# Inverse norms and the augmentation row from one set of spreading matmuls

### Which function is being tuned?

```python
# L0
xn = xn / jnp.maximum(jnp.linalg.norm(xn, axis=1, keepdims=True), 1e-12)
yn = yn / jnp.maximum(jnp.linalg.norm(yn, axis=1, keepdims=True), 1e-12)
inner = jnp.einsum('bcn,bcm->bnm', xn, yn)
x_sq = jnp.sum(xn * xn, axis=1)[:, :, None]
y_sq = jnp.sum(yn * yn, axis=1)[:, None, :]
dist = x_sq - 2.0 * inner + y_sq + rel_pos
_, nn_idx = jax.lax.top_k(-dist, K)
# L2, for each window
nrm = jnp.maximum(jnp.linalg.norm(nodes, axis=-1, keepdims=True), 1e-12)
xn = nodes / nrm
sq = jnp.sum(xn * xn, axis=-1, keepdims=True)
dist = sq - 2.0 * jnp.einsum('bnc,bmc->bnm', xn, xn) + sq.transpose(0, 2, 1)
_, idx = jax.lax.top_k(-dist, k)
```

### What was edited?

The matmul with ones over all nodes goes, in L0 and in L2. VectorE takes the reciprocal right after the clamp, and ScalarE takes the root of it, written 48 times side by side into a new tile of 112 x 4 x 65; the 65th column holds the Relu of the sums, which gives 1 or 0. The spreading matmuls use that tile as weights and so put out the inverse norms on 48 partitions and the row on partition 64, from where ScalarE copies it to the augmented matrices. The steps of L2's norms go from five to four, the order strings of all engines are new, and the tile of ones shrinks to one column. Besides the lines shown, SyncE's order of window index steps differs.

```diff
@@ TensorE, L0
-                pe.matmul(bank[:, 0:n], ones[0:C, :], squares[:, 0:n], start=True, stop=True).then_inc(
-                    S["ss_summed"], 1)
+                last.then_inc(S["ss_summed"], 1)
 
             def l0_unit(i):
                 n, _, _, _, _, _ = unit(i)
-                pe.wait_ge(S["n_rec"], i + 1)
+                pe.wait_ge(S["n_left"], i + 1)
+                pe.wait_ge(S["n_root"], i + 1)
                 for j in range(n // COLS):
-                    last = pe.matmul(unit_bank(i)[0:C, j * COLS:(j + 1) * COLS],
-                                     norm[i % 2][:, j:j + 1].to_broadcast([COLS, C]), ident[0:COLS, 0:COLS],
-                                     start=True, stop=True)
+                    last = pe.matmul(unit_bank(i)[0:65, j * COLS:(j + 1) * COLS], lift[i % 2][:, j, :],
+                                     ident[0:COLS, 0:COLS], start=True, stop=True)
@@ TensorE, L2
                     else:
                         pe.wait_ge(S["wn_ready"], s)
+                        pe.wait_ge(S["w_rows"], 2 * s)
...
-                    pe.matmul(bk[0][:, 0:SW], ones[0:C, :], wsq[:, :], start=True, stop=True).then_inc(
-                        S["wss_summed"], 1)
...
-                        last = pe.matmul(bk[0][0:C, n * COLS:(n + 1) * COLS],
-                                         wnorm[:, n:n + 1].to_broadcast([COLS, C]), ident[0:COLS, 0:COLS],
-                                         start=True, stop=True)
+                        last = pe.matmul(bk[0][0:65, n * COLS:(n + 1) * COLS], lift[0][:, n, :],
+                                         ident[0:COLS, 0:COLS], start=True, stop=True)
@@ ScalarE, L0
+                act.activation(lift[i % 2][:, :, 64], unit_bank(i)[0:COLS, SW:SW + PER], ACT.Relu, scale=-1.0 / TINY,
+                               bias=ones[0:COLS, 0:1]).then_inc(S["n_left"], 1)
+                act.wait_ge(S["n_rec"], i + 1)
+                act.activation(lift[i % 2][:, :, 0:C], each(norm[i % 2]), ACT.Sqrt).then_inc(S["n_root"], 1)
...
+                act.wait_ge(S["spread_done"], i + 1)
+                act.activation(buf[row:row + 1, at], unit_bank(i)[64:65, 0:n], ACT.Copy).then_inc(S["row_ready"], 1)
@@ ScalarE, L2
+                    act.activation(lift[0][:, :, 64], bk[0][0:COLS, SW:SW + PER], ACT.Relu, scale=-1.0 / TINY,
+                                   bias=ones[0:COLS, 0:1]).then_inc(S["w_left"], 1)
+                    act.wait_ge(S["w_rec"], s + 1)
+                    act.activation(lift[0][:, :, 0:C], each(wnorm), ACT.Sqrt).then_inc(S["w_root"], 1)
...
-                    act.wait_ge(S["w_clamped"], s + 1)
+                    act.wait_ge(S["w_spread"], s + 1)
                     for buf, row in ((wa[s % 2], 96), (wb[s % 2], 64)):
-                        act.activation(flat(buf[row:row + 1, :, :]), bk[0][row:row + 1, 0:SW], ACT.Relu,
-                                       scale=-1.0 / TINY, bias=ones[row:row + 1, 0:1]).then_inc(S["w_rows"], 1)
+                        act.activation(flat(buf[row:row + 1, :, :]), bk[0][64:65, 0:SW], ACT.Copy).then_inc(
+                            S["w_rows"], 1)
@@ VectorE, L0 (L2 alike)
                 dve.tensor_scalar(norm[i % 2][:, :], unit_bank(i)[0:COLS, SW:SW + PER], TINY, None, ALU.max).then_inc(
                     S["n_clamped"], 1)
+                dve.wait_ge(S["n_clamped"], i + 1)
+                dve.reciprocal(norm[i % 2][:, :], norm[i % 2][:, :]).then_inc(S["n_rec"], 1)
```

More of the change, by code:

```diff
@@ L38 @@
 GATE_STEPS = 4
-NODE_STEPS = 5
+NODE_STEPS = 4
 TABLE_STEPS = 5
@@ L85 @@
     "hx_summed", "hx_ready", "sq_ready", "ss_summed", "y_half", "y4_ready", "y_ready", "ytr_summed", "yt_ready",
-    "n_clamped", "n_rec", "spread_done", "unit_ready", "row_ready", "n_root", "scored", "topk", "gmax_ready", "msg_summed", "msg_stored",
+    "n_clamped", "n_left", "n_rec", "spread_done", "unit_ready", "row_ready", "n_root", "scored", "topk", "gmax_ready", "msg_summed", "msg_stored",
     "gc_summed", "gc_act", "fc2_summed", "fc2_out", "smap_ready", "f1_summed", "f1_act", "f2_summed", "f2_out",
@@ L110 @@
     "U": ("L0", counted(("sums", UNITS))),
-    "V": ("L0", [x for i in range(UNITS) for x in (("recip", i), ("unit", i))]),
+    "V": ("L0", counted(("unit", UNITS))),
     "P": ("L0", counted(("pooled", 1))),
@@ L141 @@
     "SP": (
-        "HP103K3I6K3I12K5I6KI6K9I6H17K"),
+        "HP103K3I6K3I6K2I6K4I6K3I6K6I6H17K"),
     "PE": (
-        "eae2HebUeUHaeHVHUVebVaeHUbVUaUHVbVPUaUVbVaUbVa2gSbaSbaSpbagSMbarSbMraSbraSMrbraSpMrbTraSTMSb2TaSTbMT"
-        "aSbMaS2TbTaSpMb2TaSMbTSpTMSNBNBS2NMSB2T2NT3BNBM2T2NS2EBETEMTE2NE3BNEMSEB2TY2NE2NETEME2TBENET3BTYMB2N"
-        "S2NBN3BEM2NSE2NENEME2T2NETES2NE2TMYBETBNETE3BM3ESBYEB3EM2T3BTE2TEMTE2NTYE2BM4EM3EY3EME2TETE2TY3TN2Bg"),
+        "eae2He2UebHaeHbeVaV2HUeUbVaVUbUVaHVb2UaP2VUbVa2gSbaSbagSbpSMarSbarSMbarSbMarSbarSpMrbTarSTMb2TaSTbMT"
+        "aSbMaS2TbTaSpMba2TSMbTSpTMSNBNSBNM2NB2TNST3BM2TBNTEBMTE2NE3BNESMNSE2T2NETN2E2TBYMBTENT3BEME2NESEN2EB"
+        "YMBENE3B2EM2NE2TSETEBYN2TBEMTET3B2ENSME2NENBEBY3EME2T3BETES2TBNME2T2EBMEYEM5EYEME2TETE2TY3TN2Bg"),
     "ACT": (
-        "eae2HebeUVUVHeUaVebH9faeUVHbH9fUVUaVH9hPb9fUVaUV9hb9faUV9hba2gbabapbagMbasbMasbasMsbaspMsbTsaMTb2TaT"
-        "bMTabMa2TbTapMb2TaMbTpTMNBNBNM2N2TNT4BNBMN2T2N3ETEMTEN2E4BMNEBY2TENETEM2NENE2TET4BNTYMB5NEM3NEN2ENME"
-        "2TENT4BE2NE2TMYBNETETEM3E5BY4EM3TEN2TMENTE4BT2NYEBM4EM3EY3EME2TETE2TY2TzT3Bg"),
+        "eae2He2Ue9fbHaeH9hb9feVaVH2UeHbVaV9fU9hbUVaHVP2UbaV9fVU9hbVa2gbabagbpMasbasMbasbMasbaspMsbTasTMb2TaT"
+        "bMTabMa2TbTapMba2TMbTpTMNBNBNM2N2TNT4BM2TBNTNEMTENENEMNE2T2NETE4BE2TBNYMTENTNEMEN3E4BEBNYMEN2ENEMNE2"
+        "TE4BTEBY2TEMTETENENMNEN4BEBEY3EME2TETE4BN2TMBNTETENM2EYEM5EYEME2TETE2TY2TzT3Bg"),
     "DVE": (
[L152 to L155, removed]
+        "cefHfH2fU2fUfhfhf4hfhfhfHfh4fHf3hVhVhfhfUHfUfhfhfh3fH2VU6fhUhVhfhfVHhf4h2U2VUgV13K3g5KGq2Ks6KGs6Ks3K"
+        "G3Ks6KsG4Kqs5KGs3K3T6KG4K4T3KG9KG3T4Kq2KG8KG2KqK4T4K2N2KGKN4K5B3NKG2K3T4K4ONKGOX5BOX4TOX3NG2KNX2OKXK"
+        "OKX3TOGXOX3NK4BZBOXNK4TG2KXOXK2OXKX2O3NXGOXK3BZ2BXOXONKGXKX2K3OXOXK3TOXGZ5BOXO4TX3NKXKGNK2OXOKXOKXK4"
+        "BGZOBOXOXKXKX3TK3NKGOKOKOKXKOK4TKNKG4BKXKOBX2O2XGZ4X5OXO2XOGZ4X3TXZ4TN6e"),
 }
@@ L201, in program @@
         ident = sb("identity", [128, 128])
-        ones = sb("ones", [128, 128])
+        ones = sb("ones", [128, 1])
         lane_i = sb("lane_int", [128, 1], I32)
@@ L219, in program @@
         wnorm = sb("window_norms", [COLS, PER])
+        lift = [sb(f"norm_columns{i}", [COLS, PER, 65]) for i in range(2)]
         yhalf = [sb(f"pool_rows{i}", [C, ROWS, SIDE // 2]) for i in range(2)]
@@ L327, in unit, with each @@
             return z - a, ysq[:, a:z], yr[:, a:z], yaug, slice(a, z), 64
+        def each(norms):
+            return norms[:, :].unsqueeze(2).to_broadcast([COLS, PER, C])
         def unit_bank(i):
@@ L359, in steps_of @@
                 l0_image[0], l3_image[0], l3_runs[0], l1_runs[0] = b, b - 2, "L3" in layers, "L1" in layers
+                l0_runs[0] = "L0" in layers
                 for layer, name, i in order:
@@ L375, in rounds @@
             steps_of("L3", IMAGES + 1)
-        l0_image, l3_image, l3_runs, l1_runs = [0], [0], [False], [False]
+        l0_image, l3_image, l3_runs, l1_runs, l0_runs = [0], [0], [False], [False], [False]
         block = ctx.enter_context(nc.Block())
@@ L437, in _ @@
         def _(pool):
-            pool.memset(ones[:, :], 1.0).then_inc(S["consts_ready"], 1)
+            pool.memset(ones[:, :], 1.0)
+            pool.memset(ident[:, :], 1.0).then_inc(S["consts_ready"], 1)
             pool.wait_ge(S["consts_ready"], 1)
-            pool.affine_select(out=ident[:, :], in_=ones[:, :], compare_op=ALU.is_equal, fill=0.0, base=0,
+            pool.affine_select(out=ident[:, :], in_=ident[:, :], compare_op=ALU.is_equal, fill=0.0, base=0,
                                pattern=[[-1, 128]], channel_multiplier=1).then_inc(S["consts_ready"], 1)
@@ L489, in l0_sums @@
                 for j in range(n // COLS):
-                    pe.matmul(bank[0:COLS, SW + j:SW + j + 1], squares[:, j * COLS:(j + 1) * COLS], ones[0:C, 0:1],
-                              start=True, stop=True)
-                pe.matmul(bank[:, 0:n], ones[0:C, :], squares[:, 0:n], start=True, stop=True).then_inc(
-                    S["ss_summed"], 1)
+                    last = pe.matmul(bank[0:COLS, SW + j:SW + j + 1], squares[:, j * COLS:(j + 1) * COLS],
+                                     ones[0:C, 0:1], start=True, stop=True)
+                last.then_inc(S["ss_summed"], 1)
             def l0_unit(i):
                 n, _, _, _, _, _ = unit(i)
-                pe.wait_ge(S["n_rec"], i + 1)
+                pe.wait_ge(S["n_left"], i + 1)
+                pe.wait_ge(S["n_root"], i + 1)
                 for j in range(n // COLS):
-                    last = pe.matmul(unit_bank(i)[0:C, j * COLS:(j + 1) * COLS],
```

(59 more changed lines are left out.)

7 lines of the change are left out of this document (2 added, 5 removed).

### What does the profiler show before the change?

The page is one execution under the profiler, slowest core; times in us unless marked ns, Lnnn a source line. Parts: engine busy times, 40 slices in busy tenths (PEclk is TensorE's granted clock), DMA queues, the critical chain, the costliest instruction groups (busy, mean ns, idle before and its releaser), DMA issues.

```text
span 7057.3 us, 77478 instructions
## 1 busy us (share of the span) xinstructions
PE 6304.4 (89%) x23296; PEld 2967.2 (42%) x23296; DVE 5366.3 (76%) x12236; ACT 3770.7 (53%) x6453; POOL 3462.7 (49%) x3608
## 2 busy tenths in 40 slices
PE   4569899998989999898999989899998989999785
PEld 2124444444434444443444444344443434444342
DVE  5628879696887969688796978879696887969726
ACT  1123646556465655646565564656556465655545
POOL 1737547272754727365372736537273653727300
PEclk9559898887988889798888889888788988879886
DMA  1213223131322213122131312213131221313100
GB/s 30 59 18 66 46 48 60 33 69 25 68 48 48 57 32 71 27 67 49 45 60 30 72 29 67 49 45 60 30 72 29 67 49 42 62 29 69 24 13 16
DMA packets 265192, 331.36 MB, mean 47 GB/s; under 512 B 136224, under 2 KB 199328, under 8 KB 263968
## 3 DMA queue, kind: packets, MB, share of 16 engines
q1 hardware_dynamic: 142368, 229.26, 12.0%
q0 software_dynamic: 115200, 86.93, 9.9%
q10 hardware_dynamic: 7168, 9.64, 0.5%
HBM read 312.59 MB, written 12.95 MB: 46 GB/s over the span
## 4 chain that ended last, share of the span: by engine, by line
PE 71%; DVE 12%; ACT 5%; issue 5%; POOL 4%; DMA 3%; DVEq 0%; SPq 0%; POOLq 0%; ACTq 0%
PE ps_bank L587 20%; PE ps_bank L667 9%; PE ps_scores L522 8%; POOL gathered_nodes L457 4%; PE ps_bank L572 3%; PE ps_bank L600 3%; PE ps_l L553 2%; PE ps_scores L479 2%; PE ps_bank L645 2%; PE ps_l L558 2%; PE ps_bank L681 2%; PE ps_messages L499 2%; DMA x_image<-x_dram 1%; PE ps_bank L699 1%; PE ps_bank L626 1%
## 5 line engine op out<-in xcount | busy, mean ns | idle before, releaser
L457 POOL DMA_INDIRECT gathered_nodes<-pooled_nodes,neighbours x3600 | 3461.8, 962 | 3145.4 <-DVE neighbours L1037 2056.8
L587 PE MATMUL ps_bank<-l_hidden_padded,l_tap_diagonals 128*128 128x392 f32 (+1 forms) x3840 | 1524.8, 550 | 19.6 <-ACT l_hidden_padded L771 19.6
L667 PE MATMUL ps_bank<-one_hot,layer_space 128*96 128x288 f32 x3136 | 1048.9, 463 | 147.0 <-DVE one_hot L1131 97.6
L587 PEld LDWEIGHTS ps_bank<-l_hidden_padded,l_tap_diagonals 128*128 128x128 f32 x3840 | 779.8, 208 | 716.2 <-issue 390.9
L667 PEld LDWEIGHTS ps_bank<-one_hot,layer_space 128*96 128x96 f32 x3136 | 491.1, 178 | 691.1 <-issue 325.3
L781 ACT ACTIVATE layer_space<-ps_bank,bn_shift,bn_scale 128x392 f32<-128x392 f32 (+1 forms) x320 | 220.4, 689 | 1028.9 <-PE ps_bank L587 1028.6
L522 PE MATMUL ps_scores<-y_unit_augmented,x_unit_augmented 97*128 97x512 f32 (+3 forms) x1600 | 741.3, 592 | 26.3 <-DVE scores L1021 25.6
L1168 DVE SCALAR_TENSOR_TENSOR l_tap_sums<-l_hidden_padded,l_taps,l_tap_sums 128x448 f32<-128x448 f32 x896 | 589.9, 679 | 13.5
L840 ACT ACTIVATE layer_space<-ps_bank,l_shift,packed_vectors 96x288 f32<-96x288 f32 x800 | 433.0, 584 | 246.6 <-PE ps_bank L667 242.2
L522 PEld LDWEIGHTS ps_scores<-y_unit_augmented,x_unit_augmented 97*128 97x128 f32 (+1 forms) x1600 | 309.1, 214 | 461.3 <-issue 319.6
L840 ACT ACTIVATE edge_hidden<-ps_bank,l_shift,packed_vectors 96x288 f32<-96x288 f32 x768 | 415.6, 583 | 163.1 <-PE ps_bank L667 159.1
(11 more groups left out here) (191 smaller groups left out, 9208.9 us busy)
## 6 DMA issues: line engine op xcount, KB each, us to landing
rel_tile<-rel_dram SPq DMA_DIRECT2D x384, 392.0 KB
gathered_nodes<-pooled_nodes,neighbours POOLq DMA_INDIRECT x3600
x_image<-window_index_table SPq DMA_DIRECT2D x112, 288.0 KB
x_image<-window_index_table SPq DMA_DIRECT2D x112, 216.0 KB
x_image<-x_dram SPq DMA_DIRECT2D x16, 588.0 KB, 6.5
out_dram<-out_strip ACTq DMA_DIRECT2D x112, 84.0 KB, 1.9
rel_tile<-rel_dram SPq DMA_DIRECT2D x16, 196.0 KB
pooled_nodes<-pooled_by_node SPq DMA_DIRECT2D x16, 147.0 KB, 2.5
```

What stands on the lines that cost most here:

```text
L457: pool.indirect_dma_start(gath[t % FLIGHT][0:tile_width(t), k, :], None, ytab, bass.IndirectOffsetOnAxis(idx[0:tile_width(t), t, k:k + 1], ...
L587: last = pe.matmul(bk[2 + i % 2][:, 0:(z - a) * SIDE], diag1[:, c, m, dx, :], hp[:, c, m:m + z - a, dx:dx + SIDE], start=(m == 0 and dx == ...
L667: pe.matmul(edge_bank(q)[0:2 * C, 0:HALF * K], ba[s % 2][:, u, :], oh[e % 4][:, i * HALF:(i + 1) * HALF, :], start=True, stop=True).then_i ...
```

### How long did it take before?

| what | before |
|---|---|
| median of 3 runs | 7075.97 us (7061.27 to 7085.36) |
| profiled execution, its own time | 7059.06 us |
| its span | 7057.3 us |
| TensorE busy, matmuls | 6304.4 us (89%) |
| VectorE busy | 5366.3 us (76%) |
| ScalarE busy | 3770.7 us (53%) |
| mean granted TensorE clock | 0.85 |
| chain that ended last, TensorE's share | 71% |

### What was expected?

TensorE was taken to bound the first layer's norms, with TensorE and VectorE nearly full in the window layer. Gains of 160 and 35 us, less 25 us for the clock, take 170 us off 7076: 6906 us, range 6800 to 7040.

### Did it help?

The kernel now needs 3.7% less time.

| what | before | after |
|---|---|---|
| median | 7074.82 us (7061.27 to 7085.36, 4 runs) | 6817.3 us (6800.45 to 6824.98, 4 runs) |
| ratio to before | | 0.9634, 95% interval 0.9608 to 0.966 |
| span of the profiled execution | 7057.3 us | 6798.7 us |
| TensorE busy | 6304.4 us | 5932.2 us |
| VectorE busy | 5366.3 us | 5385.5 us |

The kernel is 257.5 us faster. Two lines of the page of after: busy time by engine, and the chain that ended last by engine.

What follows compares the result with a forecast made beforehand.

Steps and rivals of the forecast that it cites:

- Direction and bound: First layer's norms: TensorE sets the pace, busy in all 20 us of each 20 us stretch; kernel faster by over 0.3%, chance 0.84.
- The first layer's matmuls: First layer (L492): 144 matmuls of 448 columns go, 187 us at 1.30 us each; about 160 us come off the end.
- The allowance for the clock: TensorE: 25 us taken off the gain, as the clock may fall more often when dense matmuls go and one-column ones stay.
- The way to a slower kernel that was named: First layer's clock falls towards 0.5, window layer's rows come later: about 7130 us; chance of slower 0.09.
- The window layer: Window layer (L621): 112 matmuls, 145 us busy, go; VectorE keeps all its work, so about 35 us come off.
- The small terms: ScalarE's wider root and small Relu add 0.2 and 0.2 us a unit; row copy costs as the Relu, spreading about the same.
- The saved hop: Norms: reciprocal directly after the clamp saves one hop between engines; no size of its own given.

### Why was the prediction right, and which of its terms were off?

Two stretches of a round of the main loop are used here. The unit stretch, in which the first layer's norms are made, runs from the transfer of the round's image to its first scores; the window stretch, with the window layer, runs from its first feature matmul to the next image's transfer. Their lengths are means of the 13 rounds from the third on. The dense matmul is the one with ones over 448 columns. The old flow is root, then reciprocal; the new flow is reciprocal, then root into the wide tile, with the row out of the spreading.

The main cause: the kernel fell from 7074.8 to 6817.3 us because the dense matmuls left TensorE's queue, which is worth 171 us by itself, and because the engines got a new order of steps, which brought most of the rest. The old kernel without the dense matmuls took 6900.4 us (7071.0 before, on the same chip); the new order and flow on top of that bring 83 us, and no less with the first layer's old flow kept (6802.0 us). The new kernel with them put back took 7050.2 us, and without them 6817.3, so in the new order they are worth 233 us. With them still in, the new order and flow bring only 21 us (7071.0 to 7050.2): they win 7.6 us a round in the unit stretch (93.3 to 85.7) and lose 7.8 us in the window stretch (191.7 to 199.5). So neither part alone makes the gain, and the two do not simply add.

**Direction and bound, right.** The prediction said that TensorE sets the pace where the first layer's norms are made. In the loop the only stretch that got clearly shorter is that one, from 93.3 to 78.9 us a round.

**The first layer's matmuls, mis-sized.** The prediction took 1.30 us for each of the nine in a round, 187 us in all, and let 160 us come off the end. The trace has the 187 us: the matmuls of this line were busy 187.4 us. But they are worth 7.0 us a round in the old order and 6.8 in the new, 0.78 us each. The first two rounds gained 14 us each, so all 16 unit stretches together are 127 us shorter, and with the matmuls put back in the first layer alone the kernel lost 124 us. The busy time at a low clock was counted as if nearly all of it came back. In a round of the loop, what left was 6.9 us of full-clock work (64.7 to 57.8; busy time less half of its low part). Less of the busy time ran at the low clock, 41.6 instead of 51.8 us, which is worth 5.1 us; and TensorE stood idle for 5.0 us more (2.7 to 7.7), since other waits then ended last.

**The new order, left out.** The prediction had no term for the order strings. They brought another 7 us a round: with the old flow and no dense matmul the unit stretch is 86.3 us in the old order and 79.1 us in the new one. With the new flow in the new order it is 78.9. So the order is the second cause. Of the 7.2 us, 4.5 are clock (41.6 to 32.6 us busy at the low level), 2.0 are idle time (7.7 to 5.7 us) and 0.7 full-clock work. These are TensorE's matmuls before, in the ninth round (start us, us, instruction):

```profile
3351.24 2.19 PE L587 MATMUL ps_bank<-l_hidden_padded,l_tap_diagonals 128*128 128x392 f32 x5
3353.36 0.84 PE L490 MATMUL ps_messages<-ones,squares 48*112 48x1 f32 x7
...
3355.00 0.85 PE L490 MATMUL ps_l<-ones,squares 48*112 48x1 f32 x8
3355.72 1.00 PE L492 MATMUL ps_l<-squares,ones 48*128 48x448 f32 x2
...
3357.43 0.82 PE L572 MATMUL ps_bank<-x_current_and_done,packed_weights 48*64 48x392 f32 x2
3358.23 1.32 PE L681 MATMUL ps_bank<-x_current_and_done,packed_weights 48*128 48x448 f32 x2
3359.48 1.72 PE L479 MATMUL ps_scores<-x_image,packed_weights 48*48 48x448 f32 x2
3361.13 1.73 PE L499 MATMUL ps_messages<-identity,norms 112*48 112x112 f32 x8
3362.79 1.73 PE L479 MATMUL ps_scores<-x_image,packed_weights 48*48 48x448 f32 x2
3364.45 1.65 PE L490 MATMUL ps_messages<-ones,squares 48*112 48x1 f32 x8
3365.96 1.84 PE L492 MATMUL ps_messages<-squares,ones 48*128 48x448 f32 x2
3367.72 1.73 PE L499 MATMUL ps_l<-identity,norms 112*48 112x112 f32 x8
3369.38 1.86 PE L681 MATMUL ps_bank<-x_current_and_done,packed_weights 48*128 48x448 f32 x2
3371.17 6.54 PE L587 MATMUL ps_bank<-l_hidden_padded,l_tap_diagonals 128*128 128x392 f32 x12
```

From 3353.4 us on it ran only short steps that read 48 of the 128 partitions (one-column sums, features, the dense matmul and others), then spreadings too, and no depthwise group (L587, which reads all 128) until 3371.2 us. The clock fell at 3358.8 us, as the stretches before and behind that time show (length, TensorE busy, ..., granted clock in the third column from the end):

```profile
3352.00:3358.80 6.80, 6.80 (x35) 3.52 (x33) 3.53 (x8) 4.28 (x8) 0.00 (x0) 1.00 0.00 0
3358.80:3375.90 17.10, 17.10 (x41) 8.18 (x40) 4.24 (x11) 14.62 (x20) 0.00 (x0) 0.50 0.00 1
```

The feature matmul L479 then takes 1.72 us (its like in the kernel after, L486 below, 0.95), and the clock stayed low for 17.1 us; the next depthwise group took 6.54 us. And after, at the same place in the round:

```profile
3235.96 0.82 PE L578 MATMUL ps_bank<-x_current_and_done,packed_weights 48*64 48x392 f32 x2
3236.71 1.02 PE L685 MATMUL ps_bank<-x_current_and_done,packed_weights 48*128 48x448 f32 x2
3237.65 0.95 PE L486 MATMUL ps_scores<-x_image,packed_weights 48*48 48x448 f32 x2
3238.53 4.22 PE L593 MATMUL ps_bank<-l_hidden_padded,l_tap_diagonals 128*128 128x392 f32 x12
3242.68 1.02 PE L685 MATMUL ps_bank<-x_current_and_done,packed_weights 48*128 48x448 f32 x2
3243.63 0.98 PE L506 MATMUL ps_messages<-identity,norm_columns 112*65 112x112 f32 x8
3244.54 0.88 PE L578 MATMUL ps_bank<-x_current_and_done,packed_weights 48*64 48x392 f32 x4
```

Here a depthwise group of twelve 128x392 matmuls (L593, 4.22 us) stands between the features and the spreading, and the clock stays full: the spreading L506 takes 0.98 us, against 1.73 for L499 before. Once more short steps follow, and at 3249.5 us the clock falls here too; but the next depthwise group starts 1.6 us later (in the kernel before it was 12.3 us), and the low clock lasts 6.8 us instead of 17.1. It is no accident of one round: from 22 to 42 us after the issue of the image's transfer, the three kernels with the old order are at the low clock for 14.6 to 17.4 us (means of 13 rounds), and the six with the new order, dense matmul or not, for 3.6 to 5.5 us. That the order of steps changes the clock is shown by the runs; that it is this depthwise group which does it is read from the traces, as no run moved the group alone. By the Trainium skill, page "TensorE: Matmul & The Clock Gate", section "Terms", the loss is the throttled time times the part of the clock withheld, here half. The trace comes near it: the dense matmul's pair of passes took 0.99 us at the full level (2.4 GHz) and 1.84 us at the half level (1.2 GHz), so 0.85 us of the 1.84 was lost.

**The allowance for the clock, wrong in sign.** The prediction took off 25 us because the clock might fall more often when a dense matmul goes and the one-column ones stay. The low part of the busy time went down, from 51.8 to 41.6 us a round, by the removal alone. The way to a slower kernel that was named, a first layer at a clock near 0.5 and about 7130 us, did not happen.

**The window layer, off the other way in the loop.** The prediction gave 35 us, and called TensorE and VectorE nearly full there from a stretch of 30 us; over the window stretch of the ninth round each is busy 167 of 190.7 us. In the old order the removal is worth 1.4 us a round there (191.7 to 190.3), hardly more than the scatter of the rounds, so something else ends last; that it is VectorE is not shown. In the kernel after the stretch is 192.4 us. The later row copies are not the reason: without them it is 191.9 us. In the new order the same matmuls cost 7.1 us a round (199.5), and the difference is mostly clock. Taking them out lowers the full-clock work by about 5.5 us in either order (142.7 to 137.2 in the old, 140.7 to 135.3 in the new). In the new order it also takes 6.7 us off the busy time at the low clock (64.3 to 57.6, worth 3.4 us), and TensorE's idle time grows by 1.7 us; in the old order that low part does not fall (51.3 to 52.7), and the idle time grows by 3.4 us. With the new flow the window stretch runs 46.8 us of its busy time at the low clock in the old order and 57.6 us in the new one: the new order loses clock there, 5.4 us a round. Full-clock work is 1.7 us less and idle time 2.2 us, so that 1.5 us is left (190.9 to 192.4). Why the clock is low for longer there was not traced.

**The small terms.** The wide root cost 0.16 us more (362 against 204 ns) and the new small Relu 0.26 us, near the 0.2 and 0.2 us forecast, and the row copy 0.54 us against 0.63 for the Relu. The spreading costs the same with 65 rows out as with 48, as was forecast: eight of its matmuls took 0.98 and 0.97 us at full clock.

**The saved hop, worth nothing.** The prediction held the reciprocal right behind the clamp for a gain. With root and then reciprocal as separate small steps of the first layer in the new order (and the row written as a constant), the unit stretch is 79.1 us and the kernel takes 6802.0 us, no slower than after at 6817.3.

The errors partly cancelled, and that the time fell inside the range, near its lower end (6800), is in part luck. The forecast was 160 + 35 - 25 = 170 us. The profiled executions differ by 259 us: the first layer's matmuls 127 us in place of 160, the order and flow in the unit stretches 112 us in place of nothing, the rest of the loop 9 us lost in place of 35 won, no loss by the clock in place of 25 us, and 29 us that come behind the last round's unit stretch. These 29 us stay open. Two kernels that differ only in the first layer's flow, whose unit stretches in the last round are alike (78.1 and 77.5 us), have 790.1 and 804.4 us from the start of that round to the end, so this part differs by half of that amount between profiled executions for reasons not traced.

### What carries over to other kernels?

Price a matmul that goes by its time at the full clock, from the records, and count what the low clock adds apart: busy time that disappears partly comes back as idle time of the same engine. When a diff has a new order of steps, it is a change of its own with a term of its own, and the cheapest way to see it is the fourth corner (old flow, new order). Look at the clock in every stretch that an order touches: here it came back where the norms are made and was lost in the window layer. On this kernel the places that pay seem to be those where a long depthwise group stands among the short steps; that is a reading of traces that is worth a run of its own.

### What did the runs show of the hardware?

- TensorE's clock fell, and stayed low for 17 us, while matmuls ran back to back: 6.80 us busy of 6.80 before the fall, at a granted clock of 1.00, and 17.10 of 17.10 behind it at 0.50, in the kernel before. The Trainium skill, page "TensorE: Matmul & The Clock Gate", section "What's actually happening", puts the low level down to idleness; here the engine ran one-column sums and matmuls that read 48 of 128 partitions before the fall, not nothing.
- VectorE's reciprocal is dear by element: 178 ns for 112x4, 1352 ns for 112x192, that is 6.2 ns for each further element of a partition ((1352 - 178) / 188). ScalarE's root of the same 112x192 took 362 ns. So it was good that the root, and not the reciprocal, writes the wide tile.
- ScalarE's copy of one row of 448 out of PSUM took 535 ns, the Relu with scale and bias on the same shape 627 ns.
